# A four-layer graph network on one core: 32 steps without a loop, and three additions moved from GpSimd to VectorE

**Trace summary.** One profiled execution on the slowest core, in us unless ns is written; L12 is line 12 of the kernel. 1 busy time (PEld: TensorE's weight loads), 2 busy tenths in 40 slices (PEclk: granted clock), 3 DMA queues, 4 the chain that ended last, 5 costly groups with the idle time before them and its releaser, 6 DMA issues.

```text
span 984.4 us, 20387 instructions
## 1 busy us (share of the span) xinstructions
PE 912.5 (93%) x6496; PEld 852.2 (87%) x6496; DVE 832.8 (85%) x3346; ACT 806.3 (82%) x1922; POOL 353.5 (36%) x302
## 2 busy tenths in 40 slices
PE   2479999999999999999999999999999999999995
PEld 2468999999898998989989899889989899999984
DVE  4578999999798898989989799799979799998764
ACT  2547988889877888989978798798888788889864
POOL 3343334333433332433433343333344334332310
PEclk9859999999999999999999999999999999999998
DMA  5000011111001111010111011011101011100000
GB/s 161 0 22 22 23 33 34 33 34 32 14 23 35 33 33 30 16 35 23 33 34 33 14 34 31 25 34 34 33 13 33 24 33 34 33 12 13 11 12 21
DMA packets 53394, 29.00 MB, mean 29 GB/s; under 512 B 2464, under 2 KB 53024, under 8 KB 53152
## 3 DMA queue, kind: packets, MB, share of 16 engines
q1 hardware_dynamic: 53280, 27.55, 9.5%
HBM read 19.15 MB, written 8.39 MB: 28 GB/s over the span
## 4 chain that ended last, share of the span: by engine, by line
PE 77%; DVE 8%; ACT 7%; issue 5%; POOL 1%; SPq 1%; DMA 0%; DVEq 0%; ACTq 0%; POOLq 0%
PE bank_conv L864 10%; PE bank_conv L865 10%; PE bank_conv L866 10%; PE bank_c L857 7%; PE bank_a L857 6%; PE bank_a L851 4%; PE bank_rb L857 3%; PE bank_in L857 3%; PE bank_hn L857 2%; PE bank_rb L957 2%; PE bank_z L864 2%; PE bank_z L866 2%; PE bank_z L865 2%; PE bank_rb L865 2%; PE bank_rb L866 2%
## 5 line engine op out<-in xcount | busy, mean ns | idle before, releaser
L864 PE MATMUL bank_conv<-c_hi,w_hi 128*128 128x264 f32 (+1 forms) x544 | 160.6, 295 | 10.3 <-DVE c_lo L633 10.3
L865 PE MATMUL bank_conv<-c_lo,w_hi 128*128 128x264 f32 (+1 forms) x544 | 158.3, 291 | 0.0
L866 PE MATMUL bank_conv<-c_hi,w_lo 128*128 128x264 f32 (+1 forms) x544 | 158.2, 291 | 0.0
L864 PEld LDWEIGHTS bank_conv<-c_hi,w_hi 128*128 128x128 f32 x544 | 105.1, 193 | 14.1 <-DVE c_lo L633 12.8
L401 POOL TENSOR_TENSOR q<-pin,neg_half 128x4 f32<-128x4 f32 x32 | 36.7, 1146 | 218.0 <-DVE pin L703 218.0
L865 PEld LDWEIGHTS bank_conv<-c_lo,w_hi 128*128 128x128 f32 x544 | 104.9, 193 | 2.6
L866 PEld LDWEIGHTS bank_conv<-c_hi,w_lo 128*128 128x128 f32 x544 | 104.8, 193 | 0.0
L607 DVE BATCH_NORM_STATS2 st<-x 128x6 f32<-128x128 f32 x384 | 83.4, 280 | 17.7 <-issue 16.5
L385 POOL TENSOR_TENSOR rsd<-pind,neg_half 128x8 f32<-128x8 f32 x32 | 53.3, 1665 | 116.2 <-DVE pind L790 116.2
L864 PE MATMUL bank_conv<-cs_hi,w_hi 128*128 128x256 f32 x288 | 85.1, 296 | 9.3 <-issue 9.3
L387 POOL TENSOR_TENSOR rs<-pin,neg_half 128x4 f32<-128x4 f32 x32 | 42.3, 1321 | 124.7 <-DVE pin L831 124.7
(11 more groups left out here) (211 smaller groups left out, 3095.9 us busy)
## 6 DMA issues: line engine op xcount, KB each, us to landing
x_in<-in_x SPq DMA_DIRECT2D x32, 256.0 KB, 2.9
adj_in<-in_adj SPq DMA_DIRECT2D x32, 256.0 KB, 3.2
out<-x SPq DMA_DIRECT2D x32, 256.0 KB, 2.3
w_raw<-in_conv_t SPq DMA_DIRECT2D x1, 1088.0 KB, 6.7
w_raw<-in_ih_t SPq DMA_DIRECT2D x1, 384.0 KB, 6.4
w_raw<-in_hh_t SPq DMA_DIRECT2D x1, 192.0 KB, 6.1
b_bc<-in_rows SPq DMA_DIRECT2D x2, 64.0 KB, 2.9
w<-in_w_t SPq DMA_DIRECT2D x1, 64.0 KB, 2.8
```

The costliest lines, as they stand in the source:

```text
L864: nc.tensor.matmul(dst, w_hi[:, w], hi, start=start, stop=False)
L865: nc.tensor.matmul(dst, w_hi[:, w], lo, start=False, stop=False)
L866: return nc.tensor.matmul(dst, w_lo[:, w], hi, start=False, stop=stop)
```

**Starting point.**

| | before |
|---|---|
| time, median of 3 runs | 984.6 us (981.63 to 984.77) |
| profiled execution: time, span | 986.2 us, 984.4 us |
| TensorE busy | 912.5 us (93%), 6,496 matmuls |
| VectorE busy | 832.8 us (85%), 3,346 instructions |
| ScalarE busy | 806.3 us (82%), 1,922 instructions |
| GpSimd busy | 353.5 us (36%), 302 instructions |
| mean granted TensorE clock | 0.969 |
| GpSimd: x2b, ho, he, mean of one | 1.29, 0.75, 0.75 us |
| VectorE, mean of one 128x512 / 128x256 operation with f32 operands | 0.66 to 0.75 / 0.48 us |
| chain that ended last | TensorE 77%, VectorE 8%, ScalarE 7%, issue 5%, GpSimd 1% |

**Reference program.**

```python
x = x + L0(relu(layernorm(x)), adj)   # GCN: normalised (adj + I) @ (h W + b), ReLU
x = x + L1(relu(layernorm(x)), adj)   # layer norm, x W_self + (I - A_norm) xn W_neigh, softplus
x = x + L2(relu(layernorm(x)), adj)   # d adj d (h W) + bias
x = x + L3(relu(layernorm(x)))        # conv1, batch norm, conv2 (17 taps), batch norm; exp(-dist) @ msg; GRU gates
...
```

**Change tried.** The hardware loop is gone: all bodies are written out on each engine. The additions x2b, ho and he leave GpSimd's queue and stand in VectorE's. GpSimd keeps the powers, in another order. The queues of VectorE, ScalarE and TensorE are reordered throughout: operations stand earlier or later in the body, some in the neighbouring body; their number, shapes and results are the same. Cut to the core of it (the rest of the diff is of the same kind as the moves shown):

```diff
@@ -287,13 +285,7 @@
             def peeled(k):
                 body(k, k // 2, k % 4, {ahead: 1 <= k + ahead <= NG for ahead in range(-3, 6)})
 
-            always = {ahead: True for ahead in range(-3, 6)}
-            for k in range(-4, 4):
-                peeled(k)
-            with eng.Fori(1, NG // 4 - 1) as j:
-                for s in range(4):
-                    body(j * 4 + s, j * 2 + s // 2, s, always)
-            for k in range(NG - 4, NG + 4):
+            for k in range(-4, NG + 4):
                 peeled(k)
 
         block = ctx.enter_context(nc.Block())
...
@@ -379,36 +371,25 @@
 
             def body(k, u, s, on):
                 p, q = s % 2, (s + 1) % 2
+                if k == 0:
+                    constants()
+                if on[1]:
+                    pool.wait_ge(S["pin2_done"], k + 1)
+                    nc.gpsimd.tensor_tensor(rs2[:], pin2[:], neg_half[:, 0:G], ALU.pow).then_inc(S["rs2_done"], 1)
+                if on[2]:
+                    pool.wait_ge(S["pin1_done"], k + 2)
+                    nc.gpsimd.tensor_tensor(q1[:], pin1[:], neg_half[:, 0:G], ALU.pow).then_inc(S["q1_done"], 1)
+                    pool.wait_ge(S["cin_done"], k + 2)
+                    nc.gpsimd.tensor_tensor(crs[:, q], cin[:], neg_half[:, 0:8], ALU.pow).then_inc(S["crs_done"], 1)
+                if on[1]:
+                    pool.wait_ge(S["pin3_done"], k + 1)
+                    nc.gpsimd.tensor_tensor(rs3[:], pin3[:], neg_half[:, 0:G], ALU.pow).then_inc(S["rs3_done"], 1)
...
-                if on[2]:
-                    if isinstance(k, int):
-                        wait(pool, S["loads_consts"], N_CONSTS * 16)
-                    pool.wait_ge(S["x2_done"], k + 2)
-                    nc.gpsimd.tensor_tensor(x2b[:], x2[:], b2_bc[:].unsqueeze(1).broadcast_to([P, G, P]),
-                                            ALU.add).then_inc(S["x2b_done"], 1)
-                if isinstance(k, int) and k == -1:
-                    constants()
-                if on[2]:
-                    pool.wait_ge(S["pin2_done"], k + 2)
-                    nc.gpsimd.tensor_tensor(rs2[:], pin2[:], neg_half[:, 0:G], ALU.pow).then_inc(S["rs2_done"], 1)
-                if on[3]:
-                    pool.wait_ge(S["pin1_done"], k + 3)
-                    nc.gpsimd.tensor_tensor(q1[:], pin1[:], neg_half[:, 0:G], ALU.pow).then_inc(S["q1_done"], 1)
-                    pool.wait_ge(S["cin_done"], k + 3)
-                    nc.gpsimd.tensor_tensor(crs[:, p], cin[:], neg_half[:, 0:8], ALU.pow).then_inc(S["crs_done"], 1)
-                if on[1]:
-                    pool.wait_ge(S["peb_done"], k + 1)
-                    nc.gpsimd.tensor_tensor(ho[:], parity(ht[:, p], 1), pe_sb[:, 1], ALU.add).then_inc(S["ho_done"], 1)
-                    pool.wait_ge(S["pea_done"], k + 1)
-                    nc.gpsimd.tensor_tensor(he[:], parity(ht[:, p], 0), pe_sb[:, 0], ALU.add).then_inc(S["he_done"], 1)
-                if on[2]:
-                    pool.wait_ge(S["pin3_done"], k + 2)
-                    nc.gpsimd.tensor_tensor(rs3[:], pin3[:], neg_half[:, 0:G], ALU.pow).then_inc(S["rs3_done"], 1)
 
             steps(pool, body)
 
...
+                if on[1]:
+                    if k < 2:
+                        wait(dve, S["loads_consts"], N_CONSTS * 16)
+                    dve.wait_ge(S["x2_done"], k + 1)
+                    nc.vector.tensor_tensor(x2b[:], x2[:], b2_bc[:].unsqueeze(1).broadcast_to([P, G, P]),
+                                            ALU.add).then_inc(S["x2b_done"], 1)
+                if on[2]:
+                    dve.wait_ge(S["cs0_done"], k + 2)
+                    nc.vector.tensor_tensor(cin[:, 4:8], cin[:, 0:4], cs0[:], ALU.add).then_inc(S["cin_done"], 1)
+                    dve.wait_ge(S["q1_done"], k + 2)
+                    nc.vector.scalar_tensor_tensor(nmq[:], mvc[:, :, 0], -1.0, q1[:], ALU.mult, ALU.mult).then_inc(S["nmq_done"], 1)
+                if on[0]:
+                    dve.wait_ge(S["peb_done"], k)
+                    nc.vector.tensor_tensor(ho[:], parity(ht[:, q], 1), pe_sb[:, 1], ALU.add).then_inc(S["ho_done"], 1)
+                if on[-1]:
+                    dve.wait_ge(S["nq_done"], k - 1)
+                    nc.vector.scalar_tensor_tensor(hd[:], nq[:], -2.0, flat(ht[:, p]), ALU.mult, ALU.add).then_inc(S["hd_done"], 1)
...
                 if on[1]:
                     dve.wait_ge(S["mv3_done"], k + 1)
                     nc.vector.tensor_scalar(pin3[:], mv3[:, :, 1], LN_EPS, None, ALU.add).then_inc(S["pin3_done"], 1)
...
                 if on[-1]:
                     dve.wait_ge(S["rz_done"], k - 1)
                     dve.wait_ge(S["hd_done"], k - 1)
                     nc.vector.scalar_tensor_tensor(zd[:], hd[:], 1.0, rz[:, 1], ALU.add, ALU.mult).then_inc(S["zd_done"], 1)
                 if on[0]:
-                    dve.wait_ge(S["conv2_done"], k)
-                    dve.wait_ge(S["ho_done"], k)
-                    nc.vector.scalar_tensor_tensor(ho[:], CQ, bns_n[:], ho[:], ALU.mult, ALU.add).then_inc(S["hq_done"], 1)
+                    dve.wait_ge(S["ex_done"], k)
+                    nc.vector.tensor_tensor(m3[:], XB, adj_t[:, (s + 3) % 4], ALU.mult).then_inc(S["m3_done"], 1)
+                if k == 0:
+                    low_weights(1)
+                if on[1]:
+                    dve.wait_ge(S["rs3_done"], k + 1)
+                    nc.vector.scalar_tensor_tensor(nm3[:], mv3[:, :, 0], -1.0, rs3[:], ALU.mult, ALU.mult).then_inc(S["nm3_done"], 1)
...
+                if on[0]:
+                    dve.wait_ge(S["conv2_done"], k)
+                    nc.vector.scalar_tensor_tensor(ho[:], CQ, bns_n[:], ho[:], ALU.mult, ALU.add).then_inc(S["hq_done"], 1)
...
+                if on[0]:
+                    dve.wait_ge(S["pea_done"], k)
+                    nc.vector.tensor_tensor(he[:], parity(ht[:, q], 0), pe_sb[:, 0], ALU.add).then_inc(S["he_done"], 1)
+                    dve.wait_ge(S["hq_done"], k)
+                    nc.vector.scalar_tensor_tensor(parity(cv, 1), CR, bns[:, 1:2], ho[:], ALU.mult, ALU.add).then_inc(S["cv_done"], 1)
...
@@ -890,21 +882,23 @@
 
             def body(k, u, s, on):
                 p, q = s % 2, (s + 1) % 2
-                if on[1]:
-                    taps_r(7, 9).then_inc(S["conv2_done"], 1)
                 if on[3]:
                     pe.wait_ge(S["z1t_done"], k + 3)
                     per_graph(XA, lambda g: z1t[:, g], lambda g: w1n[:]).then_inc(S["w1n_done"], 1)
...
+                if on[2]:
+                    pe.wait_ge(S["c1_lo_done"], k + 2)
+                    taps_p(0, 8)
+                    pe.wait_ge(S["l_lo_done"], k + 2)
+                    nc.tensor.transpose(DLT, flat(dl).bitcast(f32), ident[:]).then_inc(S["l_psum"], 1)
+                    taps_p(8, 9).then_inc(S["convp_done"], 1)
+                if on[1]:
...
                     pe.wait_ge(S["pea_done"], k + 2)
                     pe.wait_ge(S["peb_done"], k + 2)
-                    taps_q(0, 3)
+                    taps_q(0, 8)
                 if on[3]:
...
+                    pe.wait_ge(S["cs_lo_done"], k + 2)
+                    pe.wait_ge(S["pea_done"], k + 2)
+                    pe.wait_ge(S["peb_done"], k + 2)
+                    taps_r(0, 1)
+                    pe.wait_ge(S["ht_lo_done"], k + 2)
+                    split_product(GZ[:], W_HH + 1, ht_hi[:, q], ht_lo[:, q], True, False)
+                    taps_r(1, 4)
+                if on[4]:
+                    pe.wait_ge(S["z1_done"], k + 4)
+                    transposes(XA, z1).then_inc(S["z1t_psum"], 1)
                 if on[2]:
                     pe.wait_ge(S["dlt_done"], k + 2)
                     pe.wait_ge(S["drt_done"], k + 2)
                     nc.tensor.matmul(flat(XB), dlt[:], flat(drt), start=True, stop=True).then_inc(S["dist_done"], 1)
-                    taps_q(3, 8)
-                if on[4]:
-                    pe.wait_ge(S["z1_done"], k + 4)
-                    transposes(XA, z1).then_inc(S["z1t_psum"], 1)
-                if on[2]:
-                    pe.wait_ge(S["cs_lo_done"], k + 2)
-                    pe.wait_ge(S["pea_done"], k + 2)
-                    pe.wait_ge(S["peb_done"], k + 2)
-                    taps_r(0, 7)
+                    taps_r(4, 9).then_inc(S["conv2_done"], 1)
 
             steps(pe, body)
 
```

More of the change, by code:

```diff
@@ L277, in wait @@
         def wait(eng, sem, n):
-            if not isinstance(n, int):
-                eng.wait_ge(sem, n)
-            elif n > 0:
+            if n > 0:
                 eng.wait_ge(sem, min(n, NG))
@@ L341, in body @@
             def body(k, u, s, on):
-                if isinstance(k, int) and k == -3:
+                if k == -3:
                     load(0, 0)
@@ L346, in body @@
                     load_constants()
-                if not isinstance(k, int) or -3 <= k < NG - 4:
+                if -3 <= k < NG - 4:
                     load(k + 4, s % 2)
```

(207 more changed lines are left out.)

154 lines of the change are left out of this document (32 added, 122 removed).

**Estimate beforehand.** The prediction took TensorE to set the pace at 27.1 us a step, VectorE close behind, with the loop's turns costing more than either. 984.6 - 40 (turns) + 10 (additions) gave about 954 us, range 938 to 973.

**After the run.** The edit saved 2.8% of the run time.

The changed kernel takes 956.6 us (median of 4, 956.02 to 956.74) against 984.7 us before (981.63 to 985.48): a ratio of 0.9719, 95% interval 0.9698 to 0.9740, 28.1 us less. The forecast was 954 us.

A forecast was written before the change was run, and what follows sets the result against it.

The forecast's parts named there:

- The turns are what costs, and they cost more than their own gaps: Loop's five turns: VectorE waits 16.5 us in total, TensorE then idles and the clock falls; 7 to 9 us a turn.
- 40 us from the five turns: Hardware loop: writing the steps out removes five turns, 35 to 44 us, say 40, with a step at 27.1 us.
- Straight-line code brings no such wait: Written-out steps: VectorE's wait for nothing the profile shows won't occur, as in the steps already written out at both ends.
- The additions cost 10 us in all: VectorE's queue: three additions, 1.65 us a step, mostly taken up by 2.3 idle us; missed fits cost 0.3 a step.
- the wait before nm: VectorE's 0.83 us wait for GpSimd's powers: two wide operations, not one, ahead of it help take up the additions.
- a faster start: Start of the kernel: the prediction said filling and draining should stay as they are.
- The strongest way to slower: VectorE's waits stay and 1.65 us lengthen each of 32 steps: 53 us against 40 saved, 997 us; slower had chance 0.06.
- Sum: Whole kernel: 984.6 us, less 40 for the turns, plus 10 for the additions, about 954 us.

**Why the prediction was right.**

The time fell by 28.1 us because the loop's five jumps back are gone; written out, with the orders and GpSimd's additions as before, the kernel took 951.5 us against 983.3, a ratio of 0.9673 (0.9657 to 0.9689). The moved additions and new orders took 5.0 us of that back (956.6 against 951.5). The forecast of 954 us had both effects and their order of size right, and its closeness owes something to luck: both terms were too large, with opposite signs.

1. *The turns are what costs, and they cost more than their own gaps.* Right. TensorE was idle 20.7 us from 158 to 800 us in the kernel before, at a mean granted clock of 0.98, and not at all at 1.00 with the steps written out. At each turn VectorE started its next operation 3.3 us late with nothing to wait for, TensorE then waited up to 2.0 us for an operand of VectorE's (c_lo), and 45 to 47 us later it had idle time with nothing to wait for at its own jump. These two make 19.1 of the 20.7 us. In the kernel before, waits of TensorE from 158 to 940 us (total, times, longest), then its first matmul behind two of its jumps:

```profile
PE bank_conv L864 <- DVE c_lo L633: 9.8, 5, 2.0
PE bank_conv L864 <- issue: 9.3, 5, 2.3
```

```profile
314.85 0.36 PE L864 MATMUL bank_conv<-cs_hi,w_hi 128*128 128x256 f32 x1 [2.03 <-issue]
...
547.51 0.36 PE L864 MATMUL bank_conv<-cs_hi,w_hi 128*128 128x256 f32 x1 [2.29 <-issue]
```

   The idle time isn't the whole price. At the pace of the written-out kernel (4,756 matmuls in 642 us) the 4,503 matmuls that the kernel before ran in this stretch need 608 us, so it lost 34 us there; the 13 us beyond the idle time are longer matmuls, which the clock of 0.98 against 1.00 fits.

   With the 24 bodies looped in two passes, so that one turn is left, the kernel took 956.5 us, 5.0 above the one without a loop; looped code without the jump costs nothing that shows. The Trainium skill, "Runtime: NRT & Kernel Launch", section "Instruction fetch mechanics", has a rule that bears on this: a taken branch to a target outside the two instruction pages at hand forces a fetch before execution goes on. The trace agrees in that VectorE's and TensorE's idle time without a releaser, where it is longer than 0.4 us between 158 and 900 us, follows only the jumps; it names no cause for it, so the fetch itself isn't shown.

2. *40 us from the five turns.* Mis-sized: 31.8 us. The term priced a step at 27.1 us, from the 749 matmuls between 800 and 900 us; written out, the old order runs 27.40 us a step from 158 to 800 us (4,756 matmuls in 642 us, 203 a step), which is also what one step of VectorE took in the kernel before, from one pin to the next. The 17.2 steps from 300 to 800 us then need 470 us, not 465. And that stretch held four of VectorE's gaps but all five of TensorE's (at 314.85, 430.92, 547.51, 663.69 and 779.88 us), so that its loss was nearer to five turns than to four: 30 us over five is 6.0 a turn, and 5.0 to 6.4 were measured.

3. *Straight-line code brings no such wait.* Right: from 158 to 900 us the list of waits has none without a releaser for TensorE or VectorE of the changed kernel.

4. *The additions cost 10 us in all, 0.3 us a step, because VectorE's idle time takes up most of them.* Right in kind, and 5.0 us in size, half the term. VectorE gets 1.28 us a step from start to start (0.61, 0.34 and 0.33; the prediction had counted lengths, 1.65), and the step grew by only 0.26 us, from 27.40 to 27.66. The other 1.0 us went into VectorE's idle time, which is 0.94 us a step against 1.97 in the kernel that is only written out; in it the wait before nm, which takes one of GpSimd's powers, fell from 0.83 to 0.30 us, as forecast from the two wide operations that now stand ahead of it. Over 32 steps 0.26 us would be 8 us. About 2 us of the difference (an estimate, at 0.135 us a matmul) is a faster start, where the prediction had expected none: the changed kernel ran 344 matmuls in the first 100 us, the one that is only written out 330. In turn:

```profile
0.00:100.00 100.00, 60.49 (x344) 53.92 (x345) 68.85 (x300) 55.37 (x140) 32.46 (x34) 0.85 0.17 51
```

```profile
0.00:100.00 100.00, 59.59 (x330) 53.24 (x331) 65.86 (x290) 53.36 (x136) 36.70 (x39) 0.83 0.17 51
```

5. *The strongest way to slower, VectorE absorbing nothing, 53 us.* It didn't happen, but half of it is real: with the additions on VectorE and the old orders kept, the written-out kernel took 978.9 us, 27.4 more than with them on GpSimd. The new orders bring 22.3 us of that back. They don't help by themselves: with the additions on GpSimd the written-out kernel takes 951.5 us in the old orders and 967.1 in the new ones (one place for them in GpSimd's queue was tried). And without the writing out the additions and orders leave the time nearly where it was, 984.6 us (ratio 1.0018).

6. *Sum.* -40 + 10 came out as -31.8 + 5.0 = -26.8, beside a measured -28.1; the 1.3 us between them are the kernel before itself, 983.3 us beside the written-out kernel and 984.7 beside the changed one. Counted so, the additions and orders cost 3.7 us rather than 5.0. The turns gave 8 us less than forecast and the additions took 5 to 6 us less, so most of the two errors cancelled.

What stays open: which engine's jump, or which pair of them, carries the 13.6 us that looping VectorE alone (7.8) and TensorE alone (10.4) don't explain, and why the new orders need the additions on VectorE beyond the one wait that was seen (with the additions on GpSimd, VectorE waits 0.8 us a step for a power of GpSimd's before nmq, instead of 0.2).

**What to carry to other kernels.**

A hardware loop over a pipeline in which three engines are over 80% busy should be priced by its turns: here 5 to 6.4 us for each, more than the 3.3 us gap of VectorE and more than the 4.1 us for which TensorE then stood idle, so fewer and longer passes (956.5 us) gave most of what writing out gave (951.5). Price a step from a long stretch without turns, and count each engine's gaps in that stretch separately, since engines jump at different times. Where a change joins two parts, run each alone: here one part gave 32 us and the other took 5 back.

**What the runs showed of the hardware that was not expected.**

The gap of VectorE behind a jump isn't one number: 3.3 us at each of the five turns of the kernel before, 1.9 to 2.0 us where VectorE alone jumps five times, 2.2 us where all engines jump once over twelve bodies. What sets it wasn't tried. And a gap on TensorE can be followed by slow matmuls: after 1.95 us idle at one turn of the kernel before, the granted clock was 0.60 from 504 to 508 us, so mostly the lower of its two levels (1.2 GHz), and matmuls of 264 columns took 0.42 us instead of 0.29.

```profile
496.00:500.00 4.00, 4.00 (x27) 3.50 (x26) 1.66 (x3) 3.60 (x10) 2.50 (x2) 1.00 0.25 70
500.00:504.00 4.00, 2.05 (x14) 1.58 (x13) 2.86 (x12) 2.30 (x4) 0.87 (x1) 0.98 0.02 6
504.00:508.00 4.00, 4.00 (x23) 4.00 (x23) 4.00 (x24) 1.91 (x6) 0.15 (x1) 0.60 0.16 44
```

The last columns are granted clock, DMA share and GB/s. Behind the turn at 386 us, with the same 1.95 us idle, the matmuls kept their 0.29 us, so that the price of a turn differs from turn to turn.
